# Cross-attention on one core: exponents kept in three PSUM banks, shares made by ScalarE, scratch of queries and keys in another order

### What is the reference?

```python
def _L0_xattn_ref(query, key, value, Wq, Wk, Wv, Wo):      # query (32, 32, 1024), key = value = context (32, 257, 1024)
    rep = NUM_HEADS // NUM_KV_HEADS                        # 32 heads, 8 key heads, head size 32
    q = (query @ Wq).reshape(b, sq, NUM_HEADS, HEAD_DIM).transpose(0, 2, 1, 3)
    k = (key @ Wk).reshape(b, sk, NUM_KV_HEADS, HEAD_DIM).transpose(0, 2, 1, 3)
    v = (value @ Wv).reshape(b, sk, NUM_KV_HEADS, HEAD_DIM).transpose(0, 2, 1, 3)
    k = jnp.repeat(k, rep, axis=1)
    v = jnp.repeat(v, rep, axis=1)
    scores = jnp.einsum('bhqd,bhkd->bhqk', q, k) * scale
    probs = jax.nn.softmax(scores, axis=-1)
    out = jnp.einsum('bhqk,bhkd->bhqd', probs, v)
    return out.transpose(0, 2, 1, 3).reshape(b, sq, DIM) @ Wo
...
x = x + _L0_xattn_ref(_layernorm(x, axis=-1), ctx_4096, ctx_4096, ...)
x = x + _L0_attn_ref(_layernorm(x, axis=-1), eta)
x = x + _L0_ffn_ref(_layernorm(x, axis=-1), gate_w, expert_w)
```

### What was edited?

The exponents are written back into the PSUM bank of the scores. There are three such banks in place of two, and TensorE waits for the shares of three heads before, in place of the exponents of two heads before. VectorE still takes the reciprocal of the sum, but the multiplication by it moves to ScalarE, which reads the bank and writes the shares to SBUF. Of the eight turned heads of a batch ScalarE now copies one and VectorE seven (before, three and five). The scratch of queries and keys is laid out by the 32 dimensions of a head, so that each load reads one long run per partition; each store becomes four. The first product of the output moves by a bank.

```diff
 def turned_by_scalar(a):
-    return (1, 3, 4, 6, 7) if a == B - 1 else (1, 4, 7)
+    return (1, 3, 4, 6, 7) if a == B - 1 else (4,)
...
-        k_ps, v_ps, s_ps = banks[2], banks[3], banks[4:6]
+        k_ps, v_ps, s_ps = banks[2], banks[3], [banks[4], banks[5], banks[0]]
...
+        def scores(a, i, columns=SK):
+            return s_ps[(NG * a + i) % 3][:, 0:columns]
...
 # SyncE: stores and loads of the scratch
                 for part in range(2):
-                    sp.dma_start(q_dram[part, g * GB:(g + 1) * GB].rearrange("b p n -> p b n"),
-                                 qs[g % 2][part][:, :, :, :].rearrange("p b m q -> p b (m q)").bitcast(F32)).then_inc(q_stored[g % 2], 16)
+                    for r in range(4):
+                        sp.dma_start(q_dram[part, g * GB:(g + 1) * GB, :, r * GT:(r + 1) * GT].rearrange("b d n -> d b n"),
+                                     qs[g % 2][part][r * DH:(r + 1) * DH, :, :, :].rearrange("p b m q -> p b (m q)").bitcast(F32)).then_inc(q_stored[g % 2], 16)
...
-                    sp.dma_start(qcat[c * DH:(c + 1) * DH, par, :, :].rearrange("d (g j) n -> d g (j n)", g=4).bitcast(F32),
-                                 q_dram[c // 2, b].rearrange("(g d) n -> d g n", g=4)).then_inc(qcat_loaded[par], 16)
+                    sp.dma_start(qcat[c * DH:(c + 1) * DH, par, :, :].rearrange("d s n -> d (s n)").bitcast(F32), q_dram[c // 2, b]).then_inc(qcat_loaded[par], 16)
...
-                    sp.dma_start(k_dram[part, par], kT[part][:, par, :, :].rearrange("p j n -> p (j n)").bitcast(F32)).then_inc(k_stored[part], 16)
+                    for r in range(4):
+                        sp.dma_start(k_dram[part, par, :, r * 2 * SKP:(r + 1) * 2 * SKP],
+                                     kT[part][r * DH:(r + 1) * DH, par, :, :].rearrange("p j n -> p (j n)").bitcast(F32)).then_inc(k_stored[part], 16)
...
-                        sp.dma_start(kcat[par][c * DH:(c + 1) * DH, :, :].rearrange("d (g j) n -> d g (j n)", g=4).bitcast(F32),
-                                     k_dram[part, par].rearrange("(g d) n -> d g n", g=4)).then_inc(kcat_loaded[par], 16)
+                        sp.dma_start(kcat[par][c * DH:(c + 1) * DH, :, :].rearrange("d s n -> d (s n)").bitcast(F32), k_dram[part, par]).then_inc(kcat_loaded[par], 16)
...
 # ScalarE
+            def normalize(a, i):
+                act.wait_ge(rsum_ready, NG * a + i + 1)
+                act.activation(prob[a % 2][:, i, 0:2 * P], scores(a, i, 2 * P), ACT.Copy, scale=rsums[:, i:i + 1]).then_inc(prob_ready, 1)
...
+                    if s == 0 and rest:
+                        normalize(b - 2, NG - 1)
+                    if s >= 1 and heads:
+                        normalize(b - 1, s - 1)
                     if heads:
                         act.wait_ge(max_done, NG * (b - 1) + s + 1)
-                        act.activation(prob[1 - par][:, s, 0:SK], s_ps[s % 2][:, 0:SK], ACT.Exp, bias=nmax[:, 1 - par, s:s + 1],
+                        act.activation(scores(b - 1, s), scores(b - 1, s), ACT.Exp, bias=nmax[:, 1 - par, s:s + 1],
                                        accum_out=sums[:, 1 - par, s:s + 1]).then_inc(exp_done, 1)
...
 # VectorE
-            def normalize(a, i):
+            def invert_sum(a, i):
                 dve.wait_ge(exp_done, NG * a + i + 1)
                 dve.reciprocal(rsums[:, i:i + 1], sums[:, a % 2, i:i + 1]).then_inc(rsum_ready, 1)
-                dve.wait_ge(rsum_ready, NG * a + i + 1)
-                dve.tensor_scalar(prob[a % 2][:, i, 0:2 * P], prob[a % 2][:, i, 0:2 * P], rsums[:, i:i + 1], None, ALU.mult).then_inc(prob_ready, 1)
...
 # TensorE
-                        if NG * (b - 1) + s >= 2:
-                            pe.wait_ge(exp_done, NG * (b - 1) + s - 1)
-                        pe.matmul(s_ps[s % 2][:, 0:SKP], qcat[...], kcat[...], start=True, stop=True).then_inc(s_done, 1)
+                        if NG * (b - 1) + s >= 3:
+                            pe.wait_ge(prob_ready, NG * (b - 1) + s - 2)
+                        pe.matmul(scores(b - 1, s, SKP), qcat[...], kcat[...], start=True, stop=True).then_inc(s_done, 1)
...
-    q_dram = scratch("q_scratch", [2, B, P, GT], F32)
-    k_dram = scratch("k_scratch", [2, 2, P, 2 * SKP], F32)
+    q_dram = scratch("q_scratch", [2, B, DH, 4 * GT], F32)
+    k_dram = scratch("k_scratch", [2, 2, DH, 4 * 2 * SKP], F32)
```

More of the change, by code:

```diff
@@ L335, in load_qcat @@
                 par, g = b % 2, b // GB
-                sp.wait_ge(q_stored[g % 2], 32 * (g // 2) + 32)
+                sp.wait_ge(q_stored[g % 2], 128 * (g // 2) + 128)
                 for c in range(4):
-                    sp.dma_start(qcat[c * DH:(c + 1) * DH, par, :, :].rearrange("d (g j) n -> d g (j n)", g=4).bitcast(F32),
-                                 q_dram[c // 2, b].rearrange("(g d) n -> d g n", g=4)).then_inc(qcat_loaded[par], 16)
+                    sp.dma_start(qcat[c * DH:(c + 1) * DH, par, :, :].rearrange("d s n -> d (s n)").bitcast(F32), q_dram[c // 2, b]).then_inc(qcat_loaded[par], 16)
             def load_wo(c):
@@ L359, in _ @@
                     sp.wait_ge(ready, b + 1)
-                    sp.dma_start(k_dram[part, par], kT[part][:, par, :, :].rearrange("p j n -> p (j n)").bitcast(F32)).then_inc(k_stored[part], 16)
+                    for r in range(4):
+                        sp.dma_start(k_dram[part, par, :, r * 2 * SKP:(r + 1) * 2 * SKP],
+                                     kT[part][r * DH:(r + 1) * DH, par, :, :].rearrange("p j n -> p (j n)").bitcast(F32)).then_inc(k_stored[part], 16)
                 for part in range(2):
-                    sp.wait_ge(k_stored[part], 16 * b + 16)
+                    sp.wait_ge(k_stored[part], 64 * b + 64)
                     for c in (part, part + 2):
-                        sp.dma_start(kcat[par][c * DH:(c + 1) * DH, :, :].rearrange("d (g j) n -> d g (j n)", g=4).bitcast(F32),
-                                     k_dram[part, par].rearrange("(g d) n -> d g n", g=4)).then_inc(kcat_loaded[par], 16)
+                        sp.dma_start(kcat[par][c * DH:(c + 1) * DH, :, :].rearrange("d s n -> d (s n)").bitcast(F32), k_dram[part, par]).then_inc(kcat_loaded[par], 16)
                 if b == 0:
@@ L368, in _ @@
             for part in range(2):
-                sp.wait_ge(k_stored[part], 16 * B)
+                sp.wait_ge(k_stored[part], 64 * B)
             load_wo(KC - 1)
@@ L399, in place_last_keys @@
                 if b >= 2:
-                    pool.wait_ge(k_stored[0], 16 * b - 16)
-                    pool.wait_ge(k_stored[1], 16 * b - 16)
+                    pool.wait_ge(k_stored[0], 64 * b - 64)
+                    pool.wait_ge(k_stored[1], 64 * b - 64)
                 for part in range(2):
@@ L458, in q_high @@
                 if g >= 2:
-                    act.wait_ge(q_stored[g % 2], 32 * (g // 2))
+                    act.wait_ge(q_stored[g % 2], 128 * (g // 2))
                 for u in units:
@@ L520, in _ @@
                         if b >= 2:
-                            act.wait_ge(k_stored[0], 16 * b - 16)
+                            act.wait_ge(k_stored[0], 64 * b - 64)
                         act.wait_ge(k_done, b + 1)
@@ L530, in _ @@
                         if (b - 2) % (NT // 2 * BT) == 0:
-                            act.wait_ge(q_stored[(b - 2) // (NT // 2 * BT)], 64)
+                            act.wait_ge(q_stored[(b - 2) // (NT // 2 * BT)], 256)
                         for j in range(2):
@@ L545, in _ @@
                             if c == KC - 1:
-                                act.wait_ge(k_stored[0], 16 * B)
+                                act.wait_ge(k_stored[0], 64 * B)
                             act.wait_ge(chunk_loaded[c], 32)
@@ L586, in q_low @@
                 if g >= 2:
-                    dve.wait_ge(q_stored[g % 2], 32 * (g // 2))
+                    dve.wait_ge(q_stored[g % 2], 128 * (g // 2))
                 for u in units:
@@ L667, in _ @@
                         dve.wait_ge(s_done, NG * (b - 1) + s + 1)
-                        dve.reduce_max(nmax[:, 1 - par, s:s + 1], s_ps[s % 2][:, 0:SK], AXX, negate=True).then_inc(max_done, 1)
+                        dve.reduce_max(nmax[:, 1 - par, s:s + 1], scores(b - 1, s), AXX, negate=True).then_inc(max_done, 1)
                     if next_one and s in (0, 2, 4):
@@ L673, in _ @@
                     if s == 0 and rest:
-                        normalize(b - 2, NG - 1)
+                        invert_sum(b - 2, NG - 1)
                     if s >= 1 and heads:
-                        normalize(b - 1, s - 1)
+                        invert_sum(b - 1, s - 1)
                     i = (s - 2) % NG
@@ L680, in _ @@
                         if b >= 2:
-                            dve.wait_ge(k_stored[1], 16 * b - 16)
+                            dve.wait_ge(k_stored[1], 64 * b - 64)
                         dve.wait_ge(kT_h_ready, b + 1)
@@ L777, in first_product @@
                     for m, (a, b) in enumerate(PASSES):
```

(12 more changed lines are left out.)

### What does the profiler show before the change?

The page is one execution under the profiler, slowest core; times in us unless marked ns, Lnnn a source line. Parts: engine busy times, 40 slices in busy tenths (PEclk is TensorE's granted clock), DMA queues, the critical chain, the costliest instruction groups (busy, mean ns, idle before and its releaser), DMA issues.

```text
span 1061.5 us, 23587 instructions
## 1 busy us (share of the span) xinstructions
PE 979.0 (92%) x8003; PEld 886.9 (84%) x8004; DVE 697.3 (66%) x1665; ACT 478.0 (45%) x1130; POOL 376.4 (35%) x442
## 2 busy tenths in 40 slices
PE   8999759989889898989899889899999899999996
PEld 8999758989889898989899888677777688888885
DVE  6641347888888888888887878867788344454220
ACT  4321234555555555555555455632325144545331
POOL 2000433444353434444354433045464323222322
PEclk9999898999999999999999999999999999999999
DMA  9523697879798988889798987375539697588332
GB/s 307 173 81 79 182 255 163 206 188 200 183 207 192 198 193 186 200 193 204 178 215 204 225 200 199 109 246 86 100 106 248 154 336 226 140 253 260 82 78 38
DMA packets 122277, 193.02 MB, mean 182 GB/s; under 512 B 18560, under 2 KB 78144, under 8 KB 122176
## 3 DMA queue, kind: packets, MB, share of 16 engines
q1 hardware_dynamic: 113440, 170.67, 62.2%
q0 software_dynamic: 8736, 21.02, 9.3%
HBM read 152.59 MB, written 44.30 MB: 185 GB/s over the span
## 4 chain that ended last, share of the span: by engine, by line
PE 80%; issue 8%; DVE 7%; DMA 3%; POOL 1%; ACT 1%; POOLq 0%; SPq 0%; DVEq 0%; ACTq 0%
PE bank L1759 18%; PE bank L750 16%; PE bank L741 12%; PE bank L713 9%; PE bank L1597 8%; PE bank L789 6%; PE bank L803 3%; PE bank L870 3%; DVE cTr L602 2%; PE bank L1665 2%; DMA out_x<-x 1%; DVE nmax L668 1%; DVE pT L282 1%; PE bank L1631 1%; PE bank L778 1%
## 5 line engine op out<-in xcount | busy, mean ns | idle before, releaser
L395 POOL TENSOR_TENSOR cT_l<-cTr,cT_h 128x512 fp32r<-128x512 f32 x128 | 167.6, 1310 | 306.6 <-ACT cT_h L469 306.6
L517 ACT ACTIVATE prob<-bank,nmax 128x257 f32<-128x257 f32 x256 | 122.2, 477 | 251.1 <-DVE nmax L668 251.0
L668 DVE TENSOR_REDUCE nmax<-bank 128x1 f32<-128x257 f32 x256 | 107.8, 421 | 98.1 <-PE bank L870 98.0
L660 DVE TENSOR_SCALAR prob<-prob,rsums 128x256 f32<-128x256 f32 x256 | 165.2, 645 | 9.1
L741 PE MATMUL bank<-cT_h,wkv_h 128*128 128x256 f32 x512 | 156.0, 305 | 5.4 <-POOL cT_l L395 5.4
L750 PE MATMUL bank<-wkv_h,cT_h 128*128 128x256 f32 x512 | 154.4, 302 | 0.0
L741 PE MATMUL bank<-cT_h,wkv_l 128*128 128x256 f32 x512 | 145.6, 284 | 0.0
L741 PE MATMUL bank<-cT_l,wkv_h 128*128 128x256 f32 x512 | 145.6, 284 | 0.0
L750 PE MATMUL bank<-wkv_h,cT_l 128*128 128x256 f32 x512 | 144.2, 282 | 0.0
L750 PE MATMUL bank<-wkv_l,cT_h 128*128 128x256 f32 x512 | 144.0, 281 | 0.0
L789 PE MATMUL bank<-ident,prob 128*128 128x128 f32 x512 | 100.7, 278 | 41.7 <-DVE pT L282 40.0
(11 more groups left out here) (215 smaller groups left out, 2252.5 us busy)
## 6 DMA issues: line engine op xcount, KB each, us to landing
kcat<-k_scratch SPq DMA_DIRECT2D x128, 258.0 KB, 4.2
cx<-in_context SPq DMA_DIRECT2D x128, 256.0 KB, 6.9
raw<-in_expert_w SPq DMA_DIRECT2D x48, 512.0 KB, 7.4
qcat<-q_scratch SPq DMA_DIRECT2D x128, 128.0 KB, 6.5
k_scratch<-kT_h SPq DMA_DIRECT2D x32, 258.0 KB, 2.6
k_scratch<-kT_l SPq DMA_DIRECT2D x32, 258.0 KB, 2.7
x_in<-in_x SPq DMA_DIRECT2D x16, 512.0 KB, 8.1
expert_raw<-in_expert_w SPq DMA_DIRECT2D x16, 512.0 KB, 10.0
```

Source lines behind the costliest of these rows:

```text
L395: pool.tensor_tensor(rest, cTr[m % 2][:, :, :].rearrange("p a n -> p (a n)"), high.bitcast(F32), ALU.subtract).then_inc(cT_l_ready, 1)
L517: act.activation(prob[1 - par][:, s, 0:SK], s_ps[s % 2][:, 0:SK], ACT.Exp, bias=nmax[:, 1 - par, s:s + 1], accum_out=sums[:, 1 - par, s:s ...
L660: dve.tensor_scalar(prob[a % 2][:, i, 0:2 * P], prob[a % 2][:, i, 0:2 * P], rsums[:, i:i + 1], None, ALU.mult).then_inc(prob_ready, 1)
L668: dve.reduce_max(nmax[:, 1 - par, s:s + 1], s_ps[s % 2][:, 0:SK], AXX, negate=True).then_inc(max_done, 1)
```

### What were the times without the change?

| what | value |
|---|---|
| time before, median of 3 runs | 1054.83 us (1052.51 to 1059.51) |
| the profiled execution: its own time, its span | 1063.08 us, 1061.5 us |
| TensorE matmul busy | 979.0 us, 92% |
| VectorE busy | 697.3 us, 66% |
| ScalarE busy | 478.0 us, 45% |
| GpSimd busy | 376.4 us, 35% |
| hardware DMA queue, share of 16 engines | 113440 packets, 170.67 MB, 62.2% |
| chain that ended last | PE 80%, issue 8%, DVE 7%, DMA 3% |

### Faster or slower?

Change in run time: +6.5%.

The changed kernel takes 1125.75 us in the median (1116.49 to 1127.89) against 1054.54 us before: a ratio of 1.065, with an interval of 1.058 to 1.072. It is slower by 71 us; 1020 us had been predicted, with a range of 1006 to 1042 us. The profiled execution took 1127.84 us with a span of 1126.3 us.

A forecast was written before the change was run, and what follows sets the result against it. TensorE was taken to set the pace, busy 182.9 us of 200; of 42 us of waits ahead of the transposes over 32 steps, 35 taken back from 1054.54 us gave 1020 us, between 1006 and 1042.

The forecast's parts named there:

- the idle time ahead of the transposes: TensorE's wait for the shares in the attention loop: 1.3 us a step, 42 us over 32 steps.
- one in seven: Share of VectorE's multiplications of the shares held up by GpSimd, each making TensorE stand for 1.55 us.
- Of the 42 us I take back 35: Attention loop: gain from TensorE's wait ahead of the transposes, less than the whole since small waits remain.
- eight stores that put off the loads by 2 us: Keys too late each step: up to 64 us lost against 42 gained, 1077 us; chance of slower 0.09.
- ScalarE's added work: Eight multiplications gained, two copies given up: +2.2 us on 9.2 us a step, 11.4 of some 15.6 us.
- The slack that the prediction gave this path: From the sum over VectorE's reciprocal to ScalarE: more than a slot of slack before the transposes.
- Its longer runs should help: Longer DMA runs were to help DMA, at 0.85 of its time with less room; no size given.

The follow-up runs named there:

- the shares alone: The changed kernel with the scratch of queries and keys put back as before, one store per part: 1051.23 us, a ratio of 0.997.
- The shares alone with the copy first: The changed kernel with the old scratch put back and ScalarE's copy of the keys moved ahead in its slot: 1034.44 us, a ratio of 0.975.

### Why was the prediction wrong?

**The main cause.** The keys of the next batch come back from DRAM too late, and TensorE stands for them at the start of every step. They run a serial course within the step: projection, ScalarE's copy, VectorE's low part, stores, loads, first scores. In the kernel before it ended about 1 us ahead of need (the issue of the last load ended at 410.96 us of the trace, 4.2 us to landing, first scores at 416.30). The change makes it longer in two places: ScalarE's copy starts 1.0 us later, since it stands in line behind a share that waits for VectorE, and four stores for each part in place of one put off the loads by another 1.6 us in the step shown. Where the course is longer than TensorE's work, it sets the step: from the first scores at 384.25 us to those at 403.19 it is 5.16 us to the end of the keys' projection, 2.26 to the copy, 4.46 to the loads and 7.06 to the next first scores, 18.94 us. The idle time ahead of the first scores came to 40.4 us in 400 us, 1.9 us a step.

Shown by runs, with the shares on ScalarE in all of them: with one store for each part and the late copy 1051 us; with four stores and the late copy 1123 us, against 1126 for the whole change, which differs from it only in the layout and in how the queries are stored; with four stores and ScalarE's copy of the keys put first 1053 us; with one store and the copy first 1034 us. The waits ahead of the first scores are 0.3, 1.9, 0.9 and 0.3 us a step. So either delay alone leaves a smaller wait in the changed loop, and both together make the loss. On the kernel before, where VectorE makes the shares, the new scratch alone takes 1084 us against 1057.

**What the prediction had right.** It read the idle time ahead of the transposes as VectorE's multiplication held up by GpSimd, 2.4 us in place of 0.36 us, and said that the change would remove it. It did: that wait went from 31.0 to 5.0 us in 400 us. The trace of the kernel before bears the reading out: the 117 multiplications that no GpSimd operation overlapped took 0.35 to 0.36 us, 20 of the 189 took 2.2 to 2.4 us (one in nine, not one in seven, since others took about 1 us), and TensorE's waits there are 20 too. The Trainium skill, SBUF — State Buffer, section Who interferes with whom, says that a tensor_scalar operation of VectorE can run in a mode that takes a pair of ports shared with GpSimd, and that whichever of the two issues first has the pair for its whole operation and fully blocks the other; the trace agrees with the multiplication of 2.38 us, which began while one GpSimd operation ran and ended only after a second. With the old scratch and the copy of the keys put first, most of the gain of 35 us is there as well: 1034 us against 1063 for the kernel before, measured beside it.

**The step that failed.** "Of the 42 us I take back 35" summed a wait taken away, and left the keys' course to one sentence with a chance of 0.09. That sentence named half of the cause, eight stores that put off the loads by 2 us, and put it at 1077 us. It was measured at 1126, and two terms had been put at nothing:

- ScalarE's added work was priced by its load alone (11.4 of 15.6 us a step, so it fits). The load came out (about 11 us a step), but its order was not looked at: the share ahead of the copy of the keys waits for VectorE's reciprocal, which stands behind a maximum and a turning of the context. The slack that the prediction gave this path was slack before the transposes, not before the copy. That is 1.0 us on the keys' course, and VectorE then stands 1.56 us a step for the copy. This is also why the shares alone, with the old scratch, gained 0.3% and not 35 us: with the copy of the keys put first they take 1034 us, a ratio of 0.975.
- The clock, of which the prediction says nothing. After the wait of 2.51 us at 384.25 us TensorE's granted clock fell to 0.72 and 0.63 in the next two stretches, a mixture of its levels of 2.4 and 1.2 GHz, and six matmuls that took 0.72 us took 1.28, as the chain of that step shows (start, duration, what):

```profile
384.61 0.72 PE bank L752 x6
...
385.65 1.28 PE bank L752 x6
```

Of the 20 steps that begin between 217 and 576 us, 11 went so, after waits of 1.95 to 3.21 us. They took 5.1 us from the first scores to the scores of slot 2 and 19.5 us in all; the nine others, after waits of 1.10 to 1.75 us, took 3.6 and 18.1 us. The slow stretch is the projection of the keys itself, so it lies on the keys' course and makes the next keys late too. 1.5 us in 11 of 20 steps is 0.84 us a step, some 27 us in 32 steps: an estimate from these steps, over a third of the loss of 71 us. All of TensorE's busy time rose by more, from 15.4 to 16.7 us a step or 40 us, but not all of that is the clock: the shares alone, at a clock of 1.00, have 15.8 us. The idle time itself grew only by 0.75 us a step, since the old wait of 1.3 us went away. The old wait of 1.55 us had left the clock at 1.00. The Trainium skill, TensorE: Matmul & The Clock Gate, section What's actually happening, says that the clock is halved for want of activity and has just these two levels; the trace agrees.

**Layout.** "Its longer runs should help" found nothing. Two kernels differ only in the layout and in how the queries are stored, the whole change and the one with the scratch of before but four stores for each part of the keys: they take 1126 and 1123 us, the DMA share times the step is 15.1 and 15.3 us, and the loads of the keys land in 4.5 and 4.4 us. With the long runs there are fewer packets (1842 in place of about 2600 a step in the hardware queue), and each takes longer (125 in place of 89 ns).

**Not settled.** The shares alone with the copy first stay at 16.0 us a step because six steps of 24 end in a wait ahead of the next scores, while the others take 15.5 to 15.7 us. Why the keys come late in just these was not tried. Nor is it known why four stores, 1.85 us to issue in the step shown, took 2.6 to 2.9 us in several steps of other runs.

### What carries over to other kernels?

When a wait is removed, write down every serial course that crosses the loop's step, with its slack, before counting the gain: here the keys through DRAM had about 1 us, and both parts of the change drew on it. Once such a course is longer than the busiest engine's work, the step is as long as the course. An operation moved to an engine with room still delays what is written behind it, so put the operation that feeds the longest course (here the copy of the keys) first in its slot. Count the transfers that one queue issues on that course: several small stores cost their issue each. Add the clock to the price of a long wait: here waits of 2.4 us in the mean, behind which TensorE's clock fell, cost another 1.5 us each.

### What did the runs show of the hardware?

- In the whole change four stores of 32 partitions took 1.85 us of SyncE's queue to issue, 0.46 us each; in the kernel before one store of 128 partitions with the same rows took 0.34 us. Here the queue's time went with the number of transfers, not with their bytes.
- Two stores whose outer dimension on the DRAM side is 4 kept the DMA engines at 0.21 to 0.29 of their time, and the loads behind them left 6.4 us after the first was issued (418.59 to 424.96 us). In the kernel before, two plain stores of the same 258 KB land in 2.6 us each, with the engines at 0.97 in the last 1.1 us, and the loads left 2.2 us after the first was issued.
- Runs of 4 and 8 KB in place of 1 and 2 KB, with the same stores, left the DMA time of a step where it was: 15.1 against 15.3 us.
- In the changed kernel TensorE's clock fell behind 11 of 20 waits ahead of the first scores, those of 1.95 to 3.21 us, and the step took 1.5 us longer to its slot 2; behind the nine of 1.10 to 1.75 us it stayed at its full level. No limit follows from this: with the old scratch and four stores it fell behind a wait of 1.81 us and not behind one of 2.21.
